# The turns of x put behind the means' products in one stage, and VectorE's divisions put two tiles back

## The edit

In `mean_rows`, TensorE goes on with the transposes of x's ten tiles when the twelve banks of products are filled, and ScalarE copies all ten out, to a part of `room` that is kept for it. VectorE makes the division of bank t - 2 in turn t, so that after the last turn four banks are left to divide where there were two. In `mean_layer` the stage of turns is gone, and its five loads are issued at the head of the list of the stage of products. The attention's turned x lies in the same new part of `room`.

```diff
@@ mean_rows
+        by_act, a0 = k.by_act, k.by_act_n
+        k.by_act_n += TILES
...
             def _(pe):
...
+                for n in range(banks, banks + TILES):
+                    if n - 8 < banks:
+
+                        pe.wait_ge(by_dve, n - 7)
+                    else:
+                        pe.wait_ge(by_act, a0 + n - 7 - banks)
+                    t = n - banks
+                    for j in range(4):
+                        last = nc.tensor.transpose(k.psum[:, n % 8, j * P:(j + 1) * P], k.x[:, t, j * P:(j + 1) * P], k.ident[:])
+                    last.then_inc(filled, 1)
...
             def _(act):
                 for t in range(TILES):
                     act.wait_ge(capped, t + 1)
                     nc.scalar.activation(log[t % 2][:], log[t % 2][:], ACT.Ln).then_inc(logged, 1)
+                for t in range(TILES):
+                    n = banks + t
+                    act.wait_ge(filled, n + 1)
+                    nc.scalar.activation(k.turned_x[:, :, t * P:(t + 1) * P], k.psum[:, n % 8].rearrange("p (j c) -> p j c", j=4),
+                                         ACT.Copy).then_inc(by_act, 1)
...
                     v.tensor_tensor(here, here, log[t % 2][:], ALU.subtract).then_inc(shifted, 1)
-                    divide(t)
-                for n in range(TILES, banks):
+                    if t >= 2:
+                        divide(t - 2)
+                for n in range(TILES - 2, banks):
                     divide(n)
@@ mean_layer
-        xt, h = (sb(n, [P, 4, COLS]) for n in ("xt2", "h_2"))
-        flip(k, TILES, (lambda t, j: k.x[:, t, j * P:(j + 1) * P], 4),
-             lambda j, w, t: xt[:, j:j + w, t * P:(t + 1) * P],
-             loads=[(wl[:], weight(a["L2_gnn_W_l"]), loaded), (wr[:], weight(a["L2_gnn_W_r"]), loaded),
-                    (bl[:], columns(a["L2_gnn_b_l"]), loaded), (g[:], columns(a["L2_gnn_gamma"]), loaded), (be[:], columns(a["L2_gnn_beta"]), loaded)])
+        xt, h = k.turned_x, sb("h_2", [P, 4, COLS])
         batch_normed(k, 4, lambda j: [(wl[:, i, j * P:(j + 1) * P], mean_t[:, i]) for i in range(4)]
                      + [(wr[:, i, j * P:(j + 1) * P], xt[:, i]) for i in range(4)],
                      lambda j, at, ps: nc.vector.tensor_scalar(h[:, j, at], ps, bl[:, j:j + 1], 0.0, ALU.add, ALU.max),
-                     h, g, be, [(loaded, 16 * 5)], next_weights.front_loads(0) + next_weights.back_loads(0, True))
+                     h, g, be, [(loaded, 16 * 5)],
+                     [(wl[:], weight(a["L2_gnn_W_l"]), loaded), (wr[:], weight(a["L2_gnn_W_r"]), loaded),
+                      (bl[:], columns(a["L2_gnn_b_l"]), loaded), (g[:], columns(a["L2_gnn_gamma"]), loaded),
+                      (be[:], columns(a["L2_gnn_beta"]), loaded)] + next_weights.front_loads(0) + next_weights.back_loads(0, True))
@@ attention_layers
-        xt = sb("xt3", [P, 4, COLS])
+        xt = k.turned_x
@@ program
-        k.room = k.keep("room", [P, TILES * 2 * 384])
+        k.room = k.keep("room", [P, TILES * 2 * 384 + 4 * COLS])
+        k.turned_x = k.room[:, TILES * 2 * 384:].rearrange("p (j n) -> p j n", j=4)
```

More of the change, by code:

```diff
@@ L1270, in keep @@
         return outer.enter_context(nc.sbuf_tensor(name, shape, dt))
-    k.p1_parts = k.room[:].bitcast(F32R)
+    k.p1_parts = k.room[:, 0:TILES * 2 * 384].bitcast(F32R)
     k.ph_parts = keep("ph_parts", [P, TILES * 3 * PAD], BF16)
@@ L2272, in attention @@
         s = [[sb(f"s{b}{hh}", [P, COLS]) for hh in range(2)] for b in range(2)]
-        pt = k.room[:, TILES * D:].rearrange("p (c h n) -> p c h n", c=TILES, h=2)
+        pt = k.room[:, TILES * D:TILES * 2 * 384].rearrange("p (c h n) -> p c h n", c=TILES, h=2)
         low = [sb(f"low{b}", [P, 2]) for b in range(2)]
```

## What the kernel has to compute

```python
def _L2_gnn_ref(x, edge_index, W_l, b_l, W_r, gamma, beta):
    src, dst, N = edge_index[0], edge_index[1], x.shape[0]
    agg = jax.ops.segment_sum(x[src], dst, num_segments=N)
    deg = jax.ops.segment_sum(jnp.ones_like(dst, jnp.float32), dst, num_segments=N)
    mean_nb = agg / jnp.maximum(deg, 1.0)[:, None]
    h = jax.nn.relu(mean_nb @ W_l.T + b_l + x @ W_r.T)
    mu = jnp.mean(h, axis=0)
    var = jnp.mean((h - mu) ** 2, axis=0)
    return (h - mu) * jax.lax.rsqrt(var + EPS) * gamma + beta

x = _layernorm(x + _L2_gnn_ref(x, edge_index, ...), axis=-1)
```

## Where the time went without the edit

| | before |
|---|---|
| median of 3 executions | 3819.52 us |
| the profiled execution, its own time | 3816.1 us |
| its span | 3814.3 us |
| TensorE busy (share of the span) | 3444.2 us (90%) |
| VectorE busy | 2574.1 us (67%) |
| ScalarE busy | 2047.9 us (54%) |
| GpSimd busy | 1786.3 us (47%) |
| mean granted TensorE clock | 0.963 of full speed |

### One profiled run, no edit

The page is one execution under the profiler, slowest core; times in us unless marked ns, Lnnn a source line. Parts: engine busy times, 40 slices in busy tenths (PEclk is TensorE's granted clock), DMA queues, the critical chain, the costliest instruction groups (busy, mean ns, idle before and its releaser), DMA issues. The chain is left out here.

```text
span 3814.3 us, 61883 instructions
## 1 busy us (share of the span) xinstructions
PE 3444.2 (90%) x17745; PEld 2359.3 (62%) x17781; DVE 2574.1 (67%) x4004; ACT 2047.9 (54%) x3863; POOL 1786.3 (47%) x1886
## 2 busy tenths in 40 slices
PE   3999849999969999699999999988799998999984
PEld 2776624445658888577777777755457774467752
DVE  6998728777869999689999999842314444134446
ACT  3887625555546666466666666610127760057731
POOL 5777765455517777489999899600000000000001
PEclk9999979999989999899999999999999999999997
DMA  6333231121347777755555555444001000000000
GB/s 163 72 59 58 37 80 48 35 59 42 106 163 215 220 214 218 187 158 158 159 160 160 158 158 157 112 167 131 0 21 55 21 8 1 22 29 21 21 1 27
DMA packets 366500, 370.29 MB, mean 97 GB/s; under 512 B 191542, under 2 KB 306610, under 8 KB 365723
## 3 DMA queue, kind: packets, MB, share of 16 engines
q1 hardware_dynamic: 297674, 202.58, 18.4%
q0 software_dynamic: 58048, 159.12, 15.4%
q10 hardware_dynamic: 10640, 6.80, 0.6%
HBM read 306.25 MB, written 61.77 MB: 96 GB/s over the span
## 5 line engine op out<-in xcount | busy, mean ns | idle before, releaser
L1965 PEld LDWEIGHTS psum<-message,scaled 128*128 128x128 f32 x1992 | 378.6, 190 | 194.0 <-issue 159.6
L1965 PE MATMUL psum<-message,scaled 128*128 128x256 f32 x1992 | 484.3, 379 | 0.0
L313 PE MATMUL psum<-other_hot,attr_parts 125*96 125x512 f32 (+1 forms) x1920 | 388.9, 363 | 69.1 <-DVE other_hot L411 68.5
L1927 POOL TENSOR_SCALAR mhot<-lane,rec_m 128x128 bf16<-128x128 f16 x332 | 443.2, 1335 | 11.9
L290 POOL DMA_INDIRECT records<-stage,index x320 | 381.5, 1192 | 131.6 <-issue 130.3
L1997 ACT ACTIVATE scaled<-mhot,rec_m 128x128 f32<-128x128 bf16 x1328 | 419.8, 390 | 2.4 <-POOL mhot L1927 2.4
L313 PEld LDWEIGHTS psum<-other_hot,attr_parts 125*96 125x96 f32 x1920 | 287.4, 165 | 170.3 <-issue 59.0
L1917 POOL DMA_INDIRECT xsrc<-xs_d,rec_m x332 | 340.8, 1026 | 98.1 <-issue 56.1
L1628 POOL DMA_INDIRECT source<-p_d,rec_h x332 | 318.3, 959 | 114.2 <-issue 103.2
L1986 ACT ACTIVATE left<-psum 128x512 f32<-128x512 f32 x332 | 198.2, 597 | 305.8 <-PE psum L1949 305.8
L2446 DVE CUSTOM_DVE_ANT_0 s<-psum,near_by 128x1280 f32<-128x1280 f32 x160 | 232.2, 1489 | 187.0 <-PE psum L2350 177.0
(11 more groups left out here) (292 smaller groups left out, 6636.7 us busy)
## 6 DMA issues: line engine op xcount, KB each, us to landing
stack<-stack_d SPq DMA_DIRECT2D x332, 128.0 KB, 3.6
stack_d<-parts SPq DMA_DIRECT2D x166, 128.0 KB
features<-in_edge_attr SPq DMA_DIRECT2D x20, 750.0 KB
near_by<-by_target_d SPq DMA_DIRECT2D x20, 640.0 KB, 4.1
w<-in_L_gnn_W SPq DMA_DIRECT2D x24, 512.0 KB, 4.2
records<-blank ACTq DMA_DIRECT2D x1, 6640.0 KB, 34.4
record<-records SPq DMA_DIRECT2D x83, 80.0 KB
rec_h<-records SPq DMA_DIRECT2D x83, 80.0 KB
```

What stands on the lines that cost most here:

```text
L313: mm = nc.tensor.matmul(ps_sums[:, c0:c0 + cw], parts[n.two][:, j, f], hot[f % HOTS][:, c0:c0 + cw], start=n.fixed and n.g == 0 and f == 0 ...
L1927: nc.gpsimd.tensor_scalar(hot[n.two][:, t], k.lane[:], record[n.slot][:, t, C_KEY:C_KEY + 1], None, ALU.is_equal).then_inc(hot_ready, 1)
L1965: last = nc.tensor.matmul(by_kind[:, 0:2 + m:1 + m], scaled[t][:, 1 + m], message[t][:, 4 + m:8:3 - m], start=False, stop=t % 2 == 1 and m ...
```

## A guess before measuring

The prediction took a chain of stages to set the end, with the mean layer's first product waiting for its last weight load; +1.7 and +2.0, about +4 us on 3819.5, gave 3823.5 us, range 3816 to 3831.

## On the chip

About level: a run takes 0.23% more time than it did.

| | before | changed |
|---|---|---|
| median | 3819.24 us (12 executions) | 3826.51 us (12 executions) |
| ratio, with its 95% interval | | 1.0023 (1.0016 to 1.0031) |
| the profiled execution, its own time | 3816.1 us | 3824.95 us |
| its span | 3814.3 us | 3823.2 us |
| TensorE busy | 3444.2 us | 3450.2 us |

The change made the kernel slower by 0.23%, some 9 us by the ratio; that is far within 2%, but clear of the interval. (One execution of the kernel before took 11705.33 us and is left out of the ratio; without it that kernel's median is 3819.13 us.)

A forecast was written before the change was run, and what follows sets the result against it.

The forecast's parts named there:

- The loads still need 9.70 us, and the removal gives nothing back: Start of the mean layer's products: loads move along, still about 9.70 us from issue to first product, nothing beside them.
- VectorE's end moves by about 1.2 us: End of the means' stage: two more divisions behind the last shift, about +1.2 us, to 2607.0.
- The means' stage ends 1.7 us later: Means' stage: turns of tiles 7 to 9 wait for the last division, one 0.60 us copy follows; end 2609.4, +1.7 us.
- Putting the divisions two tiles back opens nothing else: VectorE's loop in the means' stage: no further effect, since it waits for tiles from DMA; no size given.
- TensorE comes cold to the products, some 2 us: Mean layer's products: some 2 us of the slow clock's 2.9 us, before hidden under the loads, now fall on them.
- The rival, that the attention's weights issued right behind hold the first product some 13 us more: Mean layer's start: attention weights take bandwidth from the loads, some 13 us more, 3836 us; no chance of its own.

## Afterwards

### Why the prediction was right, and where its sum was short

It forecast 3823.5 us, 4 us more than before, with a range of 3816 to 3831; the median was 3826.51, 7 us more (9 by the ratio). The range is wide enough to hold no change as well, so the time alone confirms little, and the steps are judged from the traces. **The main cause of the measured outcome** is that the removed stage had been the cover of the weight loads: the first product had waited for the last of the loads and not for the turns. The loads moved into the next stage with their full time (9.70 us from issue to first product before, 9.75 after), so taking the stage out gave nothing back, and what came on top is bare: the means' stage ends 3.77 us later, because the turns and their copies now stand in it, and the products start slowly after 10.76 us of idle TensorE, for 2.55 us. With the same five loads issued a stage earlier, that idle time fell to 1 us, TensorE started at its fast pace, and the stretch from the last tile of counts to the layer's first drained bank was 12.17 us shorter than in the changed kernel: the ratio went from 1.0023 to 0.9993.

**"The loads still need 9.70 us, and the removal gives nothing back": right.** Measured 9.75 us.

**"VectorE's end moves by about 1.2 us": right.** It ended at 2605.84 before and at 2607.03 after, with the last tile of counts at the same moment.

**"The means' stage ends 1.7 us later": right in kind, too small, and the step that failed.** Counted from the last tile of counts it ended 3.77 us later (4.42 counted from the stage's start, of which 0.65 lie within the spread of the DMA loop). The prediction had only the turns of tiles 7 to 9 behind VectorE's last divisions, and their wait for the last of them. In fact the eight PSUM banks are taken in a ring: the turn of tile 3 of x (the fourth) needs the bank of the eighth division, and the new order of the divisions put that one behind the last shift, VectorE's last step on the last tile of counts. So TensorE stood at tile 3 from 2603.33 to 2605.22 and had seven tiles left instead of three, 28 transposes in 5.29 us without a stop; it did not wait for the last division, which ended at 2607.03. In the first part of that the copies came 0.85 us apart, the slow pace, and ScalarE waited 0.26 us for each. With the divisions alone put back in their old order in the changed kernel, five tiles were left, and the stage ended 1.15 us sooner. The other 2.62 us stay with the turns and their copies: before, nothing but the drain of a store stood behind the last division.

**"Putting the divisions two tiles back opens nothing else": right as far as it goes, but it overlooked that they hold the turns.** In the kernel before the same order cost 0.27 us from the last tile to the end of the stage, where the drain of the store covers most of it; with the turns behind the divisions it cost 1.15.

**"TensorE comes cold to the products, some 2 us": right, a little small.** Cold means at the lower granted clock; it was 2.55 us. With 60 transposes put into the wait, whose results nobody reads, they were gone: the first bank was drained 7.24 us after the first product, against 9.80 in the changed kernel and 7.25 before. The Trainium skill, TensorE: Matmul & The Clock Gate, "HAM oscillation — how this bites in real kernels", describes the same pattern, a wait for DMA after which the next run of products starts throttled; this trace agrees, with 10.76 us idle and a granted clock of 0.74 after it.

**The rival, that the attention's weights issued right behind hold the first product some 13 us more, did not come.** Five of their loads were issued between 2616.77 and 2621.27, ahead of the first product, and it came 9.75 us after the first load of the stage, against 9.70. The 13 us rested on no row.

**What is left.** The three terms, +3.77, +0.05 and +2.55, make 6.37 us of the 8.9 by which the two profiled spans differ. The means' stage started 0.66 us earlier, and its loop of the counts through DRAM took 0.65 us more; these cancel. Of the rest, 1.62 us lie in the turns of the attention's x, which are the same instructions before and after:

```profile
2713.04 5.87 PE L1035 MATMUL psum<-ident,x_rows 128*128 128x128 f32 x40 [12.40 <-PEq L1121]
2719.41 7.49 PE L1035 MATMUL psum<-ident,x_rows 128*128 128x128 f32 x40 [12.44 <-PEq L1121]
```

The first line is of the kernel before, with a granted clock of 0.77, the second of the changed one, with 0.60. The same turns took 7.0 or 7.1 us in three more kernels with the turns of the mean layer in the means' stage, and 7.15 and 7.37 us in two that keep the stage of turns: of seven traces that of the kernel before is alone with a fast one, and nothing ties these 1.62 us to the change. The last 0.9 us lie in the attention, and their cause stays open. Moving only the turned x to its new place in the kernel before gave a ratio of 0.9997 (0.9988 to 1.0005), so nothing shows that the place costs anything. The interval of the change's own ratio begins at 1.0016, that is at 6.1 us, so the three terms can be the whole of it; that they are is not shown.

### What to carry to other kernels

Before a stage is folded into another, look at what ends the wait at the start of the next one: if it is a load that was issued with the stage, the stage is cover, and the load has to be moved ahead in the same change. Where drains (the instructions that read a finished bank out) free PSUM banks for work that is newly put behind them, count which drain each new bank waits for; one that was off the path and is put later can hold the whole queue. A long wait of TensorE can cost twice, once for itself and once in the pace of what follows: here 10.76 us of idle were followed by products 2.55 us slower, while 2.53 us were followed by products at their fast pace.

### What the runs showed of the hardware

- The slow start after an idle stretch is not the same from trace to trace. After 2.40, 2.43 and 2.53 us idle the mean layer's first eight matmuls took 3.70 us in three kernels, and after 0.99 us 3.67; after 3.50 us they took 5.40, after 10.22 us 5.32 and after 10.76 us 6.26.
- An unchanged stage, the 40 transposes of x ahead of the mean layer, took 7.26, 5.92 and 6.96 us in three kernels, and in the first of these at a mean granted clock of 0.62, in the second of 0.76. The Trainium skill, TensorE: Matmul & The Clock Gate, "What's actually happening", says that such slow runs vary from one execution of a kernel to the next with the phase of the gate; these numbers agree, and their spread is as large as single terms of the sum.
- The round trip of the counts' tiles through DRAM, 20 transfers in a chain with VectorE, varied by 2.0 us (86.70 to 88.70 us from the means' first product to the last cap) in seven traces.
